# Gated cross-retention with a three-block FFN: the opening's loads by token tiles, two tiles prepared beside retention, and a half-output wait

## What was changed

The loads of slot 0's first x and ctx are cut into halves of two token tiles, interleaved with the tables. The integer weights are loaded by ScalarE's queue behind its copy of tile 4 (u == 3) and the scales behind that of tile 5 (u == 4), so that they stand behind the loads and the copies of the first tiles; both were on SyncE's queue ahead of or among the q_two copies. VectorE prepares the first six tiles of the first pair instead of all eight; the last two go the way of the later pairs (ScalarE centres, GpSimd multiplies), and TensorE turns them in bank 7 in units 1 and 2 of retention. The first slot's values are spread in two steps, and w1's LoRA sums and centring, w2's scaling and splitting move to later units, the third block's to the FFN. The bias of the first linear layers is held in three rows, not in 65, and its three bf16 parts are placed by nine small DMAs. At a pair's boundary the first state update waits for the first half of the last output alone, and the scores of unit 1 are put ahead of unit 0.

The hunks that matter (semaphore counts that only follow from six tiles, and the bias arithmetic, are left out):

```diff
@@ -30,7 +30,8 @@
 RANK = 32
 GROUP = 16
 QUERY_TILES = 4
-BIAS_ROWS = 65
+FIRST_TILES = 6
+BIAS_PARTS = 3
...
@@ -223,25 +226,26 @@
                 tiles, sides = slice(2 * half, 2 * half + 2), slice(2 * side, 2 * side + 2)
                 sp.dma_start(tab[:, tiles, sides], tab_d[:, tiles, sides]).then_inc(tab_in[half][side], 16)

-            load_x(0, 0)
-            load_tables(0, 0)
-            load_ctx(0, 0)
-            load_tables(0, 1)
-            for side in range(2):
-                load_tables(1, side)
+            def load_first(dst, src, half, done):
+                tiles = slice(T // 2 * half, T // 2 * (half + 1))
+                sp.dma_start(dst[:, 0, tiles], src[0][:, tiles]).then_inc(done, 16)
+
+            for half in range(2):
+                load_first(x, x_v, half, x_in[0] if half else x_first)
+                load_tables(half, 0)
+                load_first(ctx, ctx_v, half, ctx_in[0] if half else ctx_first)
+                load_tables(half, 1)
             load_x(0, 1)
             load_ctx(0, 1)
-            sp.dma_start(q_int[:, :, :], q_d).then_inc(q_in, 16)
             sp.wait_ge(two_zero, 1)
-            spread_half(0, 0, 0)
-
-            groups = P // GROUP
-            for k in range(NF):
-                sp.dma_start(w_scale[:, k, :],
-                             scale_d[k * groups:(k + 1) * groups].unsqueeze(1).broadcast_to([groups, GROUP, LAYERS * D])
-                             ).then_inc(scale_in[k], 16)
-            spread_half(0, 0, 1)
-            spread_queries(0, 1)
+            spread_queries(0, 0)
+            spread_half(0, 1, 0)
+            sp.wait_ge(rows_zero, 1)
+            sp.wait_ge(bias_rounded, BIAS_PARTS)
+            for j in range(BIAS_PARTS):
+                for b in range(BLOCKS):
+                    sp.dma_start(bias_rows[PAIR_W * j:PAIR_W * j + 1, b], bias_parts[b:b + 1, j]).then_inc(bias_set, 16)
+            spread_half(0, 1, 1)
             for p in range(PAIRS - 1):
                 pair(p, True)
             pair(PAIRS - 1, False)
...
@@ -304,16 +308,20 @@
             def pair(p, more):
                 for d in range(2):
                     inverse_std(p, ln_event(0, 0, d))
+                    if p == 0:
+                        scale_w2(d)
                 if p == 0:
                     scale_w2(BLOCKS - 1)
-                    for b in range(BLOCKS - 1):
-                        w2_less_high(b)
                 elif more:
                     prepare_k(p + 1, 0, 0)
                 inverse_std(p, ln_event(0, 1, 0))
-                if more:
-                    prepare_k(p + 1, 0, 0 if p == 0 else 1)
+                if p == 0:
+                    w2_less_high(0)
+                elif more:
+                    prepare_k(p + 1, 0, 1)
                 inverse_std(p, ln_event(0, 1, 1))
+                if p == 0:
+                    w2_less_high(1)
                 for d in range(2):
                     inverse_std(p, ln_event(1, 0, d))
                 for d in range(2):
@@ -321,7 +329,7 @@
                         prepare_q(p + 1, 0, d)
                     inverse_std(p, ln_event(1, 1, d))
                 if more:
-                    for t in range(1 if p == 0 else 2, 3):
+                    for t in range(0 if p == 0 else 2, 3):
                         prepare_k(p + 1, 0, t)
...
             pool.memset(q_two[:, :, :, :, :].rearrange("p s f j n -> p (s f j n)"), 0.0).then_inc(two_zero, 1)
+            for j in range(BIAS_PARTS - 1):
+                bias_less_row(j)
             pool.wait_ge(half_set, 1)
             pool.wait_ge(eps_set, 1)
             pool.wait_ge(gate_tanh, 1)
-            for s in range(SLOTS):
-                gate_rows(0, s)
+            gate_rows(0, 0)
+            for t in (2, 3):
+                prepare_k(0, 1, t)
+                prepare_q(0, 1, t)
+            gate_rows(0, 1)
             for k in range(NF):
                 pool.wait_ge(scale_in[k], 16)
             for b in range(BLOCKS):
                 scale_weight(2 * b, w1_scaled)
-            for b in range(BLOCKS - 1):
-                bias_less_row(b)
-                scale_w2(b)
             for p in range(PAIRS - 1):
                 pair(p, True)
...
@@ -508,12 +518,14 @@
                             scale_y1(p, blk + s, 1 - s, 1)
                             if more and e == 0:
                                 centre_queries(p + 1, 0, 2)
-                            if p == 0 and e == 0:
+                            if p == 0 and e == 1:
                                 centre_w1(BLOCKS - 1)
                         if more and e in (1, 2):

                             for j in range(2):
                                 evacuate_qk(p + 1, 2 * (e - 1) + j, bank[4 + 2 * s + j])
+                        if p == 0 and e == 1:
+                            split_w2(BLOCKS - 1)
                 for u in range(T, UNITS) if more else []:
                     evacuate_qk(p + 1, u, bank[4 + u % 2])
                 if more:
...
@@ -550,35 +564,54 @@

             def prepare_beside_first(u):

-                if u in (2, 4):
-                    act.wait_ge(bias_rest, u // 2)
-                    bias_part(u // 2)
-                if u in (3, 5):
-                    centre_w1((u - 3) // 2)
-                if u in (4, 5, 6):
-                    split_w2(u - 4)
-
-            act.wait_ge(const_in, 16)
-            act.activation(v_pair[:, :, :, :, :, :].rearrange("p s k h a e -> p (s k h a) e"),
-                           const[:, 0:HD].unsqueeze(1).broadcast_to([P, SLOTS * CHUNKS * HEADS, HD]),
+                if u in (1, 2):
+                    evacuate_qk(0, FIRST_TILES + u - 1, bank[7])
+                if 2 <= u < 2 + BLOCKS:
+                    dequantise(2 * u - 3)
+                if u >= UNITS - 2:
+                    centre_w1(u - UNITS + 2)
+                    split_w2(u - UNITS + 2)
+
+            act.wait_ge(eps_set, 1)
+            act.activation(v_pair[:, 0].rearrange("p k h a e -> p (k h a) e"),
+                           eps[:, 0:1].unsqueeze(1).broadcast_to([P, CHUNKS * HEADS, HD]),
                            ACT.Copy, scale=0.0).then_inc(v_zero, 1)
-            act.wait_ge(bias_centred, BLOCKS)
-            act.wait_ge(bias_set, 1)
+            act.dma_start(la[0:LORA_ROWS * RANK], la_d).then_inc(lora_in, 16)
+            act.dma_start(lbt[0:LORA_ROWS * RANK], lbt_d).then_inc(lora_in, 16)
+            act.wait_ge(bias_mean, 2)
+            act.activation(bias_f, bias_f, ACT.Identity, bias=bias_mv[0:BLOCKS, 0:1], scale=-1.0).then_inc(bias_centred, 1)
+            act.wait_ge(bias_centred, 1)
             bias_part(0)
             act.wait_ge(gate_in, 16)
             act.activation(tanh_gate[:, :], gate[:, :], ACT.Tanh).then_inc(gate_tanh, 1)
+            for j in range(1, BIAS_PARTS):
+                bias_part(j)
             act.activation(table[:, :], gate[:, :], ACT.Gelu)
-            for u in range(UNITS):
+            act.wait_ge(const_in, 16)
+            groups = P // GROUP
+            for u in range(FIRST_TILES):
                 evacuate_qk(0, u, bank[6 + u % 2])
+                if u == 3:
+                    act.dma_start(q_int[:, :, :], q_d).then_inc(q_in, 16)
+                if u == 4:
+                    for k in range(NF):
+                        act.dma_start(w_scale[:, k, :],
+                                      scale_d[k * groups:(k + 1) * groups].unsqueeze(1).broadcast_to(
+                                          [groups, GROUP, LAYERS * D])).then_inc(scale_in[k], 16)
                 if u == 1:
                     act.wait_ge(v_zero, 1)
-                    spread_values(0, 0)
-                if u in (2, T + 1):
-                    evacuate_lora(u // T)
-                if u in (T, UNITS - 2):
-                    act.wait_ge(q_in, 16)
-                    for l in (0, 2, 4) if u == T else (1, 3, 5):
-                        dequantise(l)
+                    act.wait_ge(ctx_first, 16)
+                if u in (1, 2):
+                    spread_values(0, 0, range(u - 1, u))
+                if u == 3:
+                    evacuate_lora(range(2))
+                if u == 4:
+                    evacuate_lora(range(2, LAYERS))
+            centre_queries(0, 1, 2)
+            act.wait_ge(q_in, 16)
+            for l in (0, 2, 4):
+                dequantise(l)
+            act.wait_ge(v_two_zero, 1)
             act.wait_ge(vec_in, 16)
             for p in range(PAIRS - 1):
...
@@ -724,8 +757,8 @@
                         evacuate_state(p, (u + 1) // T, NC * ((u + 1) % T))
                     if u >= 1:
                         x1_statistics(p, u - 1)
-                    if p == 0 and 1 <= u < UNITS - 1:
-                        add_lora((u - 1) // NF, (u - 1) % NF)
+                    if p == 0 and u >= UNITS // 2:
+                        add_lora((u - UNITS // 2) // NF, u % NF)
                 residual_x1(p, UNITS - 1)
                 x1_statistics(p, UNITS - 1)
```

(102 more changed lines are left out.)

12 lines of the change are left out of this document (4 added, 8 removed).

## The computation

```python
# B, S, D = 8, 512, 256; 16 heads of 16; ctx is both K and V
x = x + tanh(g_xattn) * retention(layernorm(x), ctx, ctx)
#   retention: q = xpos(Q), k = xpos(K, downscale), per head
#   out = ((q @ k.T) * D) @ v, D[n, m] = gamma_h ** (n - m) for n >= m, else 0
x = x + tanh(g_ffn) * ffn(layernorm(x))
#   ffn: h = x; for blk in range(3):
#     y = gelu(layernorm(qlora(h, 2 * blk)) * gamma + beta)      # exact gelu
#     h = qlora(y, 2 * blk + 1) + h
#   qlora(x, i) = x @ W_i.T + bias_i + (x @ la_i.T) @ lb_i.T
#   W_i = (q_i / 7.5 - 1) * scale_i, one scale for 16 columns; q_i int32
```

## Where the time went without the edit

| | before |
|---|---|
| median of 3 runs | 373.85 us (371.37 to 377.96) |
| profiled execution: time, span | 372.48 us, 370.6 us |
| PE / PEld busy | 336.6 us (91%) / 273.3 us (74%) |
| DVE / ACT / POOL busy | 247.9 (67%) / 225.3 (61%) / 191.3 us (52%) |
| mean granted TensorE clock | 0.994 of full |
| DMA issues: q_two<-qT | x64, 64 KB each, median 2.0 us to landing |
| tab<-in_tables | x4, 512 KB, 10.5 us |
| q_int<-in_qweights | x1, 1536 KB, 15.0 us |
| shared<-in_scales | x2, 768 KB |
| x<-in_x, ctx<-in_ctx | x8 each, 512 KB, 3.6 and 4.8 us |

### Its profile

The page is one execution under the profiler, slowest core; times in us unless marked ns, Lnnn a source line. Parts: engine busy times, 40 slices in busy tenths (PEclk is TensorE's granted clock), DMA queues, the critical chain, the costliest instruction groups (busy, mean ns, idle before and its releaser), DMA issues.

```text
span 370.6 us, 9353 instructions
## 1 busy us (share of the span) xinstructions
PE 336.6 (91%) x3784; PEld 273.3 (74%) x3784; DVE 247.9 (67%) x665; ACT 225.3 (61%) x456; POOL 191.3 (52%) x292
## 2 busy tenths in 40 slices
PE   0776889999999899999999899999999999999994
PEld 0565777778778788778877688778877788878772
DVE  5695497656575786756666676756666786565664
ACT  3896257767768623667868423667868524664560
POOL 4220958897869014787778013787778012412210
PEclk9999899999999999999999999999999999999999
DMA  7976003300000503300101403300101400000003
GB/s 232 381 204 155 20 2 117 115 0 23 21 16 15 157 4 118 113 2 19 38 2 28 145 5 115 115 0 14 41 5 29 144 4 4 0 3 0 0 2 113
DMA packets 20073, 23.36 MB, mean 63 GB/s; under 512 B 1853, under 2 KB 18365, under 8 KB 19902
## 3 DMA queue, kind: packets, MB, share of 16 engines
q1 hardware_dynamic: 19296, 22.03, 19.6%
q10 hardware_dynamic: 734, 0.74, 0.8%
HBM read 14.37 MB, written 4.19 MB: 50 GB/s over the span
## 4 chain that ended last, share of the span: by engine, by line
PE 67%; DVE 13%; DMA 6%; ACT 6%; POOL 3%; issue 2%; SPq 1%; DVEq 0%; ACTq 0%; POOLq 0%
PE bank L992 9%; PE bank L848 9%; PE bank L953 8%; PE bank L961 8%; PE bank L906 5%; PE bank L998 5%; PE bank L887 5%; PE bank L869 4%; PE bank L979 4%; DMA q_two<-qT 3%; DVE st L633 3%; DMA tab<-in_tables 3%; PE bank L916 3%; PE bank L952 2%; DVE u_lo L690 2%
## 5 line engine op out<-in xcount | busy, mean ns | idle before, releaser
L296 POOL TENSOR_TENSOR ve<-mv,eps 128x2 f32<-128x2 f32 x64 | 12.8, 200 | 113.0 <-DVE mv L639 112.6
L633 DVE BATCH_NORM_STATS2 st<-bank 128x6 f32<-128x256 f32 x96 | 36.4, 421 | 42.1 <-PE bank L961 42.1
L408 ACT ACTIVATE zn<-bank,rs 128x256 f32<-128x256 f32 x96 | 40.6, 478 | 31.8 <-POOL rs L298 31.5
L953 PE MATMUL bank<-w,h 128*128 128x256 f32 x192 | 56.5, 380 | 0.0
L961 PE MATMUL bank<-w,h 128*128 128x256 f32 x192 | 54.5, 379 | 0.0
L662 DVE TENSOR_TENSOR sT<-bank,const 128x512 f32<-128x512 f32 x64 | 43.2, 685 | 14.3 <-PE bank L848 14.0
L417 ACT ACTIVATE u_exact<-bank 128x256 f32<-128x256 f32 x32 | 12.3, 384 | 60.3 <-PE bank L906 60.3
L298 POOL TENSOR_TENSOR rs<-ve,minus_half 128x2 f32<-128x2 f32 x64 | 45.0, 704 | 5.0
L439 ACT ACTIVATE u_hi<-bank,vec 128x512 fp32r<-128x512 f32 x48 | 35.0, 789 | 13.2 <-PE bank L979 13.2
L992 PE MATMUL bank<-u_hi,w_hi 128*128 128x512 f32 x96 | 41.8, 435 | 0.5 <-ACT u_hi L439 0.5
L697 DVE SCALAR_TENSOR_TENSOR h<-bank,vec,h 128x512 f32<-128x512 f32 x48 | 33.7, 745 | 11.1 <-PE bank L998 10.8
(11 more groups left out here) (87 smaller groups left out, 676.3 us busy)
## 6 DMA issues: line engine op xcount, KB each, us to landing
x<-in_x SPq DMA_DIRECT2D x8, 512.0 KB, 3.6
ctx<-in_ctx SPq DMA_DIRECT2D x8, 512.0 KB, 4.8
q_two<-qT SPq DMA_DIRECT2D x64, 64.0 KB, 2.0
out<-zn SPq DMA_DIRECT2D x8, 512.0 KB, 3.8
tab<-in_tables SPq DMA_DIRECT2D x4, 512.0 KB, 10.5
q_int<-in_qweights SPq DMA_DIRECT2D x1, 1536.0 KB, 15.0
shared<-in_scales SPq DMA_DIRECT2D x2, 768.0 KB
zn<-in_bias ACTq DMA_DIRECT2D x1, 195.0 KB
```

The lines of the kernel that those rows point to most:

```text
L408: act.activation(zn[:, s, 2 * d + i, :], bank[2 * s + d][:, i * D:(i + 1) * D], ACT.Identity, scale=rs[:, s, d, i:i + 1]).then_inc(zn_read ...
L633: dve.bn_stats(st[:, s, d, i, :], src(s, d, i)).then_inc(ln_st, 1)
L953: pe.matmul(out, hT[s][:, 0, t * P:(t + 1) * P], w1[:, blk, 0, :], start=False, stop=False, skip_group_check=True)
```

## On the chip

Run time went up by 1.3%.

The changed kernel took 377.4 us (median of 4 runs, 375.42 to 379.01) against 373.52 us for the kernel before (4 runs). The medians are 3.9 us apart; the ratio is 1.013, with a 95% interval of 1.0072 to 1.0189, so the kernel became slower by 1.3%, where 366.8 us was forecast. Medians here are of all runs and ratios of the fast ones alone, without runs over 1.5% above the fastest of the same kernel. The profiled execution took 376.63 us with a span of 374.7 us, that of the kernel before 370.6 us.

The account below looks back on a forecast made before the run. The prediction took transfers, query copies queued behind large loads, to bound the first pair's start, with ScalarE limiting the opening afterwards. From 373.85 us, -8 (opening), +2 (retention) and -1 (boundaries) gave 366.8 us, between 361 and 372.

Parts of the forecast that it names:

- The opening was to win 7.5 to 8 us: Start of the first pair: with fewer loads queued ahead, tile 3's scores come at 30 to 31 us instead of 38.28.
- ScalarE was to become the opening's limit: Opening: ScalarE copies six tiles, empties six LoRA banks before the first scores and issues loads, so the wait cannot vanish whole.
- Two tiles turned in retention: Retention: two turns at 0.9 us of TensorE each, plus w1 centring, weight splitting and last LoRA sums, cost 2 us together.
- The boundaries were to give 0.3 us each: Three later pair boundaries: half-output wait and earlier scores give about 0.3 us each, 1 in all, since VectorE gates the state.
- The risk named: Opening: weights and scales land near 35 us, ScalarE stalls, GpSimd's scaling slides, first linear layer waits for w1; near 376 us.
- within 2% of before: Whole kernel: chance 0.51 of a time within 2% of before, beside 0.43 for faster and 0.06 for slower.

## Looking back

### Why the prediction was wrong

The main cause of the measured slowdown is one ScalarE instruction moved too late. The change put the rounding of the third block's second-layer weights (w_hi) behind the copies in the first pair's second GELU step. GpSimd, which subtracts it to get w_lo, stood still for 4.50 us until 90.44 us with the next pair's keys, queries and inverse deviation queued behind it in program order; TensorE idled 1.17 us for w_lo and then 3.19 us, and ran at a granted clock of 0.63 from 99.7 to 104 us. With that one instruction moved back to a place where ScalarE was idle, the changed kernel took 372.91 us, ratio 0.9984 to before instead of 1.013; with that one instruction moved late in the kernel before, that kernel took 380.52 us, ratio 1.0114.

The profiled execution of each kernel, cut at two rows of VectorE (the last residual of the first pair's retention, and the first pair's last output); times in us:

| kernel | start to last residual | to the first pair's last output | to the end |
|---|---|---|---|
| before | 65.3 | 55.5 | 249.9 |
| changed | 61.1 | 64.3 | 249.3 |
| changed, third block's rounding back | 65.5 | 58.8 | 249.4 |
| the same, and second block's w1 and w2 later | 64.6 | 56.9 | 247.9 |
| before, third block's rounding late | 64.6 | 59.8 | 248.7 |
| changed, scale loads 5 us later | 62.9 | 64.4 | 249.4 |
| changed, no scale loads | 55.9 | 64.4 | 249.4 |
| changed, boundary as before | 64.6 | 64.3 | 248.4 |

The middle column repeats to about 0.1 us where the code of that stretch is the same; the first one does not. The forecast was -8, +2 and -1, together -7, and 361 to 372 us in all; the profiled pair shows -4.2 in the first column, +8.8 in the second and -0.5 in the third, together +4.1. Point by point:

1. The opening was to win 7.5 to 8 us, as large loads would no longer stand in the queue ahead of the copies of the queries. That the loads are what the copies wait for was right; that another place and queue would free them was wrong. A copy still held the chain for 10.16 us, although the scale loads were now on another queue and issued beside it. With the scale loads issued 5 us later, tile 3's scores came 4.15 us sooner, but the copies of tiles 5 and 6 then took 11.17 us, and the kernel took 379.58 us. Each of the five profiles of a kernel with the new opening and the scale loads has one copy that holds the chain for 10.2 to 11.9 us; with no scale loads no copy held it, tile 3 was scored at 30.11 us, and the kernel took 372.6 us, ratio 0.9996. The term measured 4.4 us in the profiled pair (tile 3 at 33.89 us for 38.28), and less in others: tile 3 was scored at 37.26, 35.21 and 36.14 us in three more profiles with the same opening, and the last residual started no sooner than 64.56 us in them, where two profiles with the old opening have 65.27 and 64.61 us. So 4.2 us is the most that this opening was seen to win.

2. ScalarE was to become the opening's limit. That was right for the first scores: they waited 2.03 us for the last LoRA bank to be emptied. But issuing the loads took ScalarE's queue 0.36, 0.71 and 0.61 us, not 2.64 and 1.44 us, and beside ScalarE's copies rather than ahead of them.

3. Two tiles turned in retention, with w1's centring, the splitting and the LoRA sums crowding the end of retention, were to cost 2 us together. This is the step that failed most. From the last residual to the first pair's last output the changed kernel takes 64.3 us against 55.5 before, 8.8 more. 5.5 of them are the late rounding, which the prediction did not follow into the FFN at all: it put the splitting at the end of retention and did not ask who waits for the part moved beyond it. Another 1.8 us come back when the second block's centring and rounding, 1.6 us of ScalarE (61.23 to 62.8 us) behind a LoRA sum of VectorE, no longer stand ahead of the first normalisation of slot 1: TensorE had waited 2.51 us there. That kernel took 369.46 us, ratio 0.9893. The last 1.4 us were not separated by a run; two LoRA sums of the third block, 1.96 us of VectorE at 76.71 us, stand in the chain there, between the residual and the statistics of the next x, and not in the kernel before.

4. The boundaries were to give 0.3 us each. The reason was right: VectorE goes on from the output to the masked scores and the state, and TensorE's idle time only moved behind the scores (1.21 us ahead of the second state update, VectorE's state the releaser). The size was 0.16 us each, 82.34 against 82.17 us from output to output. In the profiled execution a half-clock stretch behind the first boundary took 1.5 us, more than the three boundaries gave. Such a stretch stands behind 4 of 15 new boundaries and none of 9 old ones in the traces, so the moved wait may bring it; that is not shown. The kernel before, in its profiled execution, lost about 1.2 us at another place, with TensorE idle for 0.97 us at 209.9 us for no reason that the trace shows, so the -0.5 us of the last column are not the boundaries' gain.

5. The risk named, that the loads land late and ScalarE stalls before the first output, was not what happened: the integer weights landed 7.0 us after their issue and were floats by 29.5 us. GpSimd's scaling did start later, at 41.77 us instead of 37.10, but without the scale loads it started at 34.71 us and the middle stretch was as long. The slow side was reached by another road; that the time named for this risk, near 376 us, is close to the 377.4 us measured is chance. So is it that the time lies within 2% of before, for which the chance had been put at 0.51: it lies there on the other side, as a gain of 4.2 us and a loss of 8.8 us partly cancel.

Between 24 and 30 us ScalarE's queue, with the scale loads, took 59.8% of the DMA engines' time and SyncE's, with the query copies, 22.0%. The Trainium skill ("DMA: Bandwidth & Descriptors", section "Queues, rings and completion order") says that the queues of SyncE and ScalarE are rows of rings on the same 16 DMA engines, and that each engine takes turns between rows packet by packet. The shares in the trace agree with that. A move to the other queue ends the place in line, not the sharing.

Of the clock, the trace shows that two matmuls of 256 columns that took 0.60 us took 1.06 us after the 3.19 us idle, at the lower level (1.2 GHz) for a part of the stretch, and 0.60 us again from 104.25 us on. The Trainium skill ("TensorE: Matmul & The Clock Gate", section "What's actually happening") says that the throttled state is the default and activity releases it; this stretch agrees. From those transposes to the next second-layer matmul it took 105.91 - 99.72 = 6.2 us, 100.97 - 96.10 = 4.9 us before; that is 1.3 us of the loss.

What stays open is why the opening of the same code differs by up to 4.4 us between executions. The traces place it: the copy that holds the chain landed at 33.85 us in one profile and at 36.1 and 37.2 us in two others, and in another it was the copy of tiles 5 and 6, which landed at 44.9 us.

### What to carry to other kernels

When preparatory work is moved to later, look up each consumer in program order, and the consumers of what stands behind that consumer in its queue: an instruction of 0.66 us cost 5.5 us because an in-order engine with critical work waited for it. Look for a place where the producing engine is idle ahead of the consumer; here one of 3.9 us lay a step earlier. A large load that shares engines with small critical copies is not out of their way on another queue or a few microseconds later: here a copy held the chain for over 10 us in each case, and in none only when the load was left out. To have it end before the copies or start after the last of them was not tried. When runs differ by as much as the change is worth, cut their traces at fixed instructions and compare stretch by stretch.

### What the runs showed of the hardware that was not expected

- 64 KB copies inside SBUF, with a median of 2.0 us to landing over the kernel, held the chain for 10 to 12 us beside 1.5 MB of broadcast scale loads, on the same queue as well as on the other one. Without those loads none took over 5.3 us to landing.
- Short half-clock stretches vary between executions of near-identical programs: the changed kernel had one at 131 us behind the first pair, three variants with the same boundary had theirs behind the second or third, and one had none. Each made its pair 1.5 us longer. The wait ahead of them was 1.2 us, and it stood at the other boundaries too, without one. The kernel with the rounding moved back ran at mean granted clocks of 0.973 to 0.988 and in 370.76 to 375.52 us; how much of that spread is the clock's was not separated.
